# The first two batches' projections in another order, and the last batch of a fused attention block cut into six parts by query tile

## The diff under test

The start: in step 0 TensorE turns the normalised batch 1 (`turn_normed(1)`) ahead of the two `turn_normed0`, whose results now lie in the two halves of psP and are evicted by one instruction of ScalarE (`turned0_first`), after `turned(1)`. The projections of batch 1 use psQ, which no longer holds a `turn_normed0` result. The statistics of batches 2 and 3 move to step 1, their normalisations, turns and evictions one step later, and so do `add_biases` and `weigh_bias`; `differences(0)` moves to step 0.

The end: only the first 12 steps (`WHOLE_GROUPS`) keep the old form. Batch 3 is six parts: parts 0 to 3 hold one group each with its second query tile (four heads by 256 keys), parts 4 and 5 two groups each with the first query tile. A part has two units to turn and exponentiate, and three areas of scores are used in turn, where there were two. The second query tile's values are weighed while parts 3 and 5 are under way; each query tile then has its own output projection, statistics, MLP and store, the second tile first, and TensorE's work for batch 2 stands between theirs. The four `keep_warm` matmuls of the end are gone. In the last part VectorE makes the fourth head's scores anew with the maximum taken off.

```diff
+PARTS = 6
+PART_UNITS = 2
+QUERY_ORDER = (1, 0)
...
-THIRD_BY_VECTOR = (1, 4, 8, 11, 12)
+THIRD_BY_VECTOR = (1, 4, 8, 11)
...
-HOLD_PRODUCTS = 4
...
+        def part_tiles(m):
+            if m < GROUPS:
+                return [(m, 1, slice(0, SEQ))]
+            first = 2 * (m - GROUPS)
+            return [(first + w, 0, slice(w * TILE, (w + 1) * TILE)) for w in range(2)]
+        def part_score(m):
+            flat = score[:].rearrange("p a g s -> p (a g s)")
+            size = GROUP * SEQ
+            return flat[:, m % 3 * size:(m % 3 + 1) * size].rearrange("p (g s) -> p g s", g=GROUP)
+        def part_prob(m, i):
+            n = PART_UNITS * m + i
+            return prob[:, n // UNITS, n % UNITS]
...
-        XN0_BANK = ["psP", "psQ", "psP", "psP"]
+        XN0_BANK = ["psP", "psP", "psP", "psP"]
...
+            def part_less_max(m):
+                pool.wait_ge(s_pmax, GROUP * m + 2)
+                for grp, t, keys in part_tiles(m):
+                    rows = part_score(m)[:, 0:2, keys]
+                    n = head_index(grp, 0)
+                    top = negmax[:, n:n + 2, t].unsqueeze(2).to_broadcast(list(rows.shape))
+                    ins = nc.gpsimd.tensor_tensor(rows, top, rows, ALU.subtract)
+                ins.then_inc(s_pless01, 1)
...
+                    differences(0)
+                if s == 1:
                     power(2, BATCHES, 3)
-                if s == 1:
+                if s == 2:
                     norm0(2)
                     norm0(3)
-                if s == 2:
-                    differences(0)
+                if s == 3:
                     keys_apart(1)
...
+            part_less_max(0)
+            without_down(1)
+            finish(0)
+            part_less_max(1)
+            residual(LATE)
+            part_less_max(2)
+            finish(1)
+            part_less_max(3)
             power2(LATE)
+            part_less_max(4)
+            part_less_max(5)
             norm2(LATE)
             residual(LAST)
             without_down(LATE)
-            power2(LAST)
-            pool.wait_ge(s_xh2, LAST + TT)
+            for k, t in enumerate(QUERY_ORDER):
+                tile_power(k, t)
             without_down(LAST)
             finish(LATE)
...
+            def turned0_first():
+                act.wait_ge(s_fill, 2)
+                act.wait_ge(s_xn0ps, 2)
+                nc.scalar.activation(xn0T[:, 0:2, 1:SEQ + 1], bank["psP"][:].rearrange("p (b n) -> p b n", b=2),
+                                     ACT.Copy).then_inc(s_xn0T, 2)
...
+            def part_less_max(m, j):
+                act.wait_ge(s_pmax, GROUP * m + j + 1)
+                for grp, t, keys in part_tiles(m):
+                    rows = part_score(m)[:, j, keys]
+                    n = head_index(grp, j)
+                    ins = nc.scalar.activation(rows, rows, ACT.Identity, scale=-1.0, bias=negmax[:, n, t:t + 1])
+                ins.then_inc(s_pless23, 1)
+            def part_exponentiate(m, i):
+                act.wait_ge(s_pturned, PART_UNITS * m + i + 1)
+                act.wait_ge(s_pv, (WHOLE_GROUPS - HELD + (PART_UNITS * m + i) // UNITS) // 2 + 1)
+                nc.scalar.activation(part_prob(m, i), bank[f"psB{i}"][:], ACT.Exp).then_inc(s_pprob, 1)
...
-                    turned0(0)
                     turned(1)
-                    turned0(1)
...
+            g = WHOLE_GROUPS - 1
+            tanh_r(1)
+            take_middle(1)
+            exponentiate(g, 0)
+            exponentiate(g, 1)
+            part_less_max(0, 2)
+            hidden(1, 0)
+            exponentiate(g, 2)
+            part_less_max(0, 3)
+            hidden(1, 1)
+            for m in range(1, PARTS - 1):
+                part_exponentiate(m - 1, 0)
+                part_exponentiate(m - 1, 1)
+                part_less_max(m, 2)
+                part_less_max(m, 3)
+                if m == 1:
+                    tanh_y(1)
+            m = PARTS - 1
+            part_exponentiate(m - 1, 0)
+            part_exponentiate(m - 1, 1)
+            part_less_max(m, 2)
+            part_exponentiate(m, 0)
+            part_exponentiate(m, 1)
             take_middle(LATE)
             hidden(LATE, 0)
             hidden(LATE, 1)
...
+            def part_row_max(m, j):
+                if m == 0:
+                    dve.wait_ge(s_turned, UNITS * (WHOLE_GROUPS - 1))
+                elif m < 3:
+                    dve.wait_ge(s_turned, UNITS * WHOLE_GROUPS)
+                else:
+                    dve.wait_ge(s_pturned, PART_UNITS * (m - 2))
+                dve.wait_ge(s_part, GROUP * m + j + 1)
+                for grp, t, keys in part_tiles(m):
+                    ins = nc.vector.tensor_tensor_reduce(
+                        out=part_score(m)[:, j, keys], in0=bank[f"psS{j}"][:, keys], in1=part_rel(grp, j, t),
+                        scale=-1.0, scalar=-MASKED, op0=ALU.add, op1=ALU.min,
+                        accum_out=negmax[:, head_index(grp, j), t:t + 1])
+                ins.then_inc(s_pmax, 1)
...
+            def tile_heads(k, t):
+                blocks = slice(t * TILE // SQUARE, (t + 1) * TILE // SQUARE)
+                dve.wait_ge(s_tpv, 2 * k + 2)
+                nc.vector.transpose(heads[:, k].rearrange("p n i g w -> p (n i g w)"),
+                                    bank["psQ"][:, 0:SEQ]).then_inc(s_theads, 1)
+                dve.wait_ge(s_theads, k + 1)
+                nc.vector.reciprocal(rsum[:, k], heads[:, k, :, 1, :, 0]).then_inc(s_trsum, 1)
+                dve.wait_ge(s_trsum, k + 1)
+                nc.vector.tensor_tensor(
+                    on[:, blocks].rearrange("p n u g w -> p (n u) g w"), heads[:, k, :, 0],
+                    rsum[:, k].unsqueeze(3).to_broadcast([128, SEQ // SQUARE, 2, HEAD_DIM]), ALU.mult).then_inc(s_ton, 1)
+                dve.wait_ge(s_ton, k + 1)
+                dve.wait_ge(s_attps, LAST)
+                nc.vector.transpose(onT[:, t * TILE:(t + 1) * TILE],
+                                    on[:, blocks].rearrange("p n u g w -> p (n u g w)")).then_inc(s_tonT, 1)
+            def tile_stats(k, t):
+                dve.wait_ge(s_tatt, k + 1)
+                dve.wait_ge(s_xb, BATCHES)
+                dve.wait_ge(s_x1b, LAST - 1)
+                nc.vector.tensor_tensor(x1[:, LAST % 2, t], bank[TILE_ATTEND_BANK[t]][:, 0:EMB], xb[:, t],
+                                        ALU.add).then_inc(s_tx1, 1)
+                dve.wait_ge(s_tx1, k + 1)
+                nc.vector.bn_stats(stats2[:, t], x1[:, LAST % 2, t]).then_inc(s_tst, 1)
+                dve.wait_ge(s_xh2, LAST)
+                dve.wait_ge(s_tst, k + 1)
+                nc.vector.bn_aggr(mv2[:, t], stats2[:, t]).then_inc(s_tmv, 1)
+                dve.wait_ge(s_tmv, k + 1)
+                nc.vector.tensor_scalar(lnb[:, 0, t:t + 1], mv2[:, t, 1:2], EPS, None, ALU.add).then_inc(s_tvar, 1)
+            def tile_norm(k, t):
+                dve.wait_ge(s_tln, k + 1)
                 dve.wait_ge(s_x2Tps, LAST)
-                for t in range(TT):
-                    nc.vector.tensor_scalar(xh2[:, t], x1[:, LAST % 2, t], mv2[:, t, 0:1], lnb[:, 1, t:t + 1],
-                                            ALU.subtract, ALU.mult).then_inc(s_xh2, 1)
+                nc.vector.tensor_scalar(xh2[:, t], x1[:, LAST % 2, t], mv2[:, t, 0:1], lnb[:, 1, t:t + 1],
+                                        ALU.subtract, ALU.mult).then_inc(s_txh, 1)
...
-                if s == 0:
+                if s == 1:
                     for b in range(2, BATCHES):
                         token_stats(b)
                     for b in range(2, BATCHES):
                         token_means(b)
                     norm_args(2, BATCHES)
-                if s == 1:
+                if s == 2:
                     dve.wait_ge(s_rstd, 4)
                     norm1(2)
-                if s == 2:
-                    add_biases()
-                    norm1(3)
                 if s == 3:
                     mix(0, xkT, C_MK, s_xk, s_kps)
+                    norm1(3)
                     mix(0, xrT, C_MR, s_xr, s_rps)
+                    add_biases()
...
+            for m in range(PARTS):
+                for j in range(GROUP):
+                    part_row_max(m, j)
+                if m == 0:
                     product(1)
-                if s == 15:
+                if m == 1:
+                    turn_heads(LATE, 1)
+                    normalise(LATE, 1)
+                    turn_back(LATE)
+                    gate_down(1)
+                if m == 2:
                     gates(1)
-            turn_heads(LAST, 1)
-            normalise(LAST, 1)
-            turn_back(LAST)
-            middle_stats(LAST)
-            last_norm2()
+                if m == 3:
+                    middle_stats(LATE)
+            part_less_max(PARTS - 1, 3)
+            tile_heads(0, QUERY_ORDER[0])
+            tile_stats(0, QUERY_ORDER[0])
+            tile_heads(1, QUERY_ORDER[1])
```

(188 more changed lines are left out.)

163 lines of the change are left out of this document (65 added, 98 removed).

## The program it belongs to

```python
# x: (32, 256, 128), 16 heads of 8
xn = _layernorm(x)
# attention block on xn
y = layernorm(xn, ln1_g, ln1_b)
q, k, v = split(y @ in_proj_w.T + in_proj_b)
attn = softmax(q @ k.T / sqrt(8) + causal_rel_pos)   # (16, 256, 256) per batch
x1 = xn + (attn @ v) @ out_w.T + out_b
s = x1 + relu(layernorm(x1, ln2_g, ln2_b) @ w1.T + b1) @ w2.T + b2     # hidden 512
# gate on xn, with xp = xn moved down by one token
r = sigmoid((mu_r * xn + (1 - mu_r) * xp) @ W_r.T)
k = (mu_k * xn + (1 - mu_k) * xp) @ W_k.T
out = x + s * silu(r * (relu(k) ** 2 @ W_v.T))
```

## The kernel as it stood

| | |
|---|---|
| median of 3 runs | 101.34 us (100.79 to 103.73) |
| the profiled execution's own time | 101.6 us |
| its span, slowest core | 99.8 us |
| spans of the eight cores | 98.0 to 99.8 us |
| mean granted clock | 0.983 on core 7, 1.0 on the seven others |
| busy PE, DVE, ACT, POOL | 90.6, 74.7, 65.3, 67.0 us |

### One profiled run, no edit

How to read it: one execution, slowest core, us unless ns; L and a number is a source line. 1 busy time by engine, 2 the same in 40 slices (tenths; PEclk the granted TensorE clock), 3 DMA queues, 4 the chain that set the end, 5 groups by cost and what they waited for, 6 DMA issues and landing times.

```text
span 99.8 us, 2787 instructions; the slowest of 8 cores (98.0 to 99.8 us)
## 1 busy us (share of the span) xinstructions
PE 90.6 (91%) x933; PEld 67.4 (68%) x933; DVE 74.7 (75%) x383; ACT 65.3 (65%) x149; POOL 67.0 (67%) x93
## 2 busy tenths in 40 slices
PE   5957869899999999999999999999999996999790
PEld 2325448586776779777676896888698664787680
DVE  4474688899996858999999788775886697066261
ACT  5023286799986976878978784679573996660520
POOL 7568568979624668894888697729860968922920
PEclk9997599999999999999999999999999999999999
DMA  2988994000000000000000000000010010000011
GB/s 55 154 162 264 334 358 202 9 0 0 0 3 7 0 0 3 7 0 0 3 7 0 0 0 10 0 0 0 24 35 0 0 56 0 7 3 0 0 53 53
DMA packets 3214, 4.51 MB, mean 45 GB/s; under 512 B 256, under 2 KB 2432, under 8 KB 3200
## 3 DMA queue, kind: packets, MB, share of 16 engines
q1 hardware_dynamic: 3200, 4.34, 15.3%
HBM read 3.81 MB, written 0.52 MB: 43 GB/s over the span
## 4 chain that ended last, share of the span: by engine, by line
PE 65%; DVE 19%; ACT 5%; issue 5%; DMA 3%; POOL 1%; ACTq 0%; POOLq 0%; DVEq 0%
PE psB L878 17%; DVE score L692 11%; PE psQ L1008 9%; PE psS L969 7%; PE psS L966 6%; PE psP L1047 6%; DMA xin<-in_x 3%; PE psS L1038 2%; ACT prob L514 2%; PE psQ L1038 2%; PE psP L1038 2%; PE psS L1062 2%; PE psB L913 2%; PE psP L878 1%; DVE score L704 1%
## 5 line engine op out<-in xcount | busy, mean ns | idle before, releaser
L692 DVE CUSTOM_DVE_ANT_0 score<-psS,relA 128x128 f32<-128x128 f32 (+1 forms) x128 | 36.9, 352 | 9.1 <-PE psS L969 9.1
L344 POOL TENSOR_TENSOR score<-negmax,score 128x256 f32<-128x256 f32 (+2 forms) x34 | 26.1, 789 | 16.2 <-DVE negmax L692 16.2
L514 ACT ACTIVATE prob<-psB 128x512 f32<-128x512 f32 x48 | 27.0, 594 | 11.4 <-PE psB L878 11.0
L878 PE MATMUL psB<-cst,score 128*128 128x128 f32 x192 | 28.0, 280 | 1.3 <-ACT prob L514 0.9
L878 PEld LDWEIGHTS psB<-cst,score 128*128 128x128 f32 x192 | 20.7, 141 | 9.5 <-issue 5.6
L506 ACT ACTIVATE score<-score,negmax 128x128 f32<-128x128 f32 (+1 forms) x54 | 20.9, 452 | 2.8 <-DVE negmax L692 2.8
L1008 PE MATMUL psQ<-prob,vst 128*32 128x256 f32 (+1 forms) x256 | 12.1, 329 | 0.0
L969 PE MATMUL psS<-kM,qT 32*128 32x256 f32 x128 | 11.4, 397 | 0.0
L966 PE MATMUL psS<-kM,qT 32*128 32x128 f32 x128 | 10.1, 332 | 1.4 <-DVE score L704 0.7
L692 DVE DVE_READ_ACCUMULATOR2_ANT negmax<- 128x1 f32 x128 | 10.4, 82 | 0.0
L1008 PEld LDWEIGHTS psQ<-prob,vst 128*32 128x32 f32 x256 | 7.2, 109 | 4.1 <-issue 1.3
(11 more groups left out here) (129 smaller groups left out, 140.8 us busy)
## 6 DMA issues: line engine op xcount, KB each, us to landing
relA<-in_rel_qk SPq DMA_DIRECT2D x4, 512.0 KB, 9.3
cst<-in_consts SPq DMA_DIRECT2D x1, 704.0 KB, 10.0
xin<-in_x SPq DMA_DIRECT2D x4, 128.0 KB, 6.0
out<-yo SPq DMA_DIRECT2D x3, 128.0 KB, 1.9
cst<-in_consts SPq DMA_DIRECT2D x1, 256.0 KB, 8.8
cst<-in_consts SPq DMA_DIRECT2D x1, 200.5 KB, 3.9
out<-yo SPq DMA_DIRECT2D x2, 64.0 KB, 1.6
```

Of the source, the lines that this page charges most:

```text
L344: ins = nc.gpsimd.tensor_tensor(rows, top, rows, ALU.subtract)
L514: nc.scalar.activation(prob[:, g % HELD, i], bank[f"psB{i % 2}"][:], ACT.Exp).then_inc(s_prob, 1)
L692: ins = nc.vector.tensor_tensor_reduce(out=score[:, g % 2, j, keys], in0=bank[f"psS{j}"][:, keys], in1=relA[:, n % HEADS, SEQ - (t + 1) * ...
L878: return nc.tensor.transpose(dst, src, ident)
```

## Expected

The prediction took two bounds: TensorE's wait for an eviction at the start and TensorE's work at the end. Gains of 0.7 and 1.0 us, 1.7 us together, took 101.3 us to 99.6 us, range 98.0 to 101.0 us.

## On the chip

Change in run time: +2.5%.

| | before | after |
|---|---|---|
| median of 6 runs | 103.44 us (100.79 to 105.27) | 103.25 us (103.02 to 103.84) |
| ratio to before, 95% interval | | 1.0247 (1.0205 to 1.0289) |
| profiled spans of the eight cores | 98.0 to 99.8 us | 99.9 to 101.1 us |
| busy PE, DVE, ACT, POOL, slowest core | 90.6, 74.7, 65.3, 67.0 us | 90.8, 77.1, 65.3, 67.2 us |

The change makes the kernel about 2.5% slower. The two medians hide it, because most of the runs of before were disturbed ones, which the ratio leaves out.

What follows compares the result with a forecast made beforehand.

Steps and rivals of the forecast that it cites:

- That the projection of batch 1 begins earlier: Start: with its turn placed first, batch 1's projection should begin about 12.1 instead of 13.25, some 1.1 us sooner.
- That 0.7 us of it is kept: Start: of the 1.1 us from the earlier projection, 0.7 us remains, since VectorE is nearly full.
- the statistics had filled a wait of VectorE in step 0: Start: statistics of batches 2 and 3 ran in step 0 while VectorE would otherwise have waited; they move to step 1.
- step 1 has no free time: Start: VectorE has no free time for the moved statistics, read from 9.93 of 10 us busy at 20 to 30 us.
- only the idle time it loses counts: Start: with VectorE full, the gain is only the idle time VectorE loses; the start was put at 0.7 us.
- That the end gains 1.0 us: Last batch: useless matmuls dropped and weighing moved ahead, less new waits, gain 1.0 us.
- 0.9 us of matmuls without a use: End: removing TensorE's matmuls that only keep it warm, 0.86 us in the profile, gains about 0.9 us.
- 0.6 us of weighing moved ahead: End: two thirds of the last batch's weighing moves ahead of the last exponential, where TensorE idles, gaining 0.6 us.
- 0.5 us of new waits: End: finer parts wait on VectorE and the last tile's chain has less TensorE work to hide behind, costing 0.5 us.
- The way to the other side: Six parts: TensorE waits 0.5 us in each for maxima or a free bank, 3 us in all, 102.6 us; chance 0.08.

Runs made afterwards that it cites:

- the end alone: Kernel before with only its last batch put into the six parts, first steps kept as before: 104.12 us median of 4 runs, against 103.13 us of before.

## Review

### Why the prediction was wrong

The forecast was 99.6 us, faster by 1.7 us: 0.7 us from the start and 1.0 us from the end. Measured were 103.25 us, outside the range of 98.0 to 101.0 us, and a ratio of 1.0247: slower where faster was expected.

The numbers below are of cores whose TensorE kept its full clock, unless another is named. Those spanned 98.6 us before and 100.65 us after. Since each core's course shifts with the arrival of one transfer, the finer measure is the time from VectorE's first maxima of step 1 to its last instruction, which repeats within 0.25 us: 82.00 us before, 84.47 us after, so 2.47 us more.

**Main cause: the moved statistics and what hangs on them.** With the new first steps and the old last batch that time was 84.29 us, 2.29 of the 2.47 us. With the statistics of batches 2 and 3, everything behind them and the masked keys of batch 1 moved back one step, the token differences in their old place too, and all else of the change kept, the same time was 82.18 us, and the cores spanned 98.6 us as before. The loss is thus made by moving that group of work. Two parts of it are measured: moving only the masked keys of batch 1 to a place where GpSimd waits brought back 1.02 us; moving only the statistics and their power back brought 0.81 us. About 0.46 us is left, which goes away when the whole group goes back; which of its members holds it, or whether the two parts add up at all, was not tried.

**That the projection of batch 1 begins earlier: right.** On core 4, at full clock, it began at 10.94 us where it had been 11.72 us. It was sized at 1.1 us from a core at a lowered clock and measured 0.78 us.

**That 0.7 us of it is kept: the step that failed.** The forecast said that the statistics had filled a wait of VectorE in step 0, that step 1 has no free time, and that "only the idle time it loses counts". A gain from earlier projections supposes that the wait is one for TensorE's scores. On the core it read, with its clock lowered, it was: behind the statistics VectorE waited 0.74 us for them.

```profile
15.35 0.29 DVE L692 CUSTOM_DVE_ANT_0 score<-psS,relA 128x128 f32<-128x128 f32 x1 [0.74 <-PE psS L969]
```

On a core at full clock (core 0) it was not:

```profile
13.87 0.29 DVE L692 CUSTOM_DVE_ANT_0 score<-psS,relA 128x128 f32<-128x128 f32 x1 [0.40 <-DMA relA<-in_rel_qk]
```

The maxima of step 1 also need a transfer, the relative positions of group 1, and it lands no earlier: VectorE began those maxima at 13.67 to 14.06 us before, at 13.06 to 14.28 us after, and on four cores of before it already waited 0.3 to 0.4 us for the transfer behind its statistics. After the change VectorE idled 2.00 us on core 4 where the statistics had stood. The order of the projections and the single eviction, left in by themselves beside the new end, are worth 0.0 us (82.18 us with them, 82.20 us without; spans of 98.6 and 98.65 us). And that step 1 has no free time was read from a row of 20 to 30 us, which holds steps 2 to 4.

**What the forecast left out: the chain on GpSimd.** It counted VectorE's time alone. But the power of the statistics (1.64 us) went from 13.74 to 18.67 us on GpSimd, in front of the subtraction of step 2's maxima, and the masked keys of batch 1, which the change also put behind the subtraction of step 3's maxima, went from 21.67 to 25.19 us. Their new place does most of that: with the statistics and the power alone back they still came at 24.22 us. TensorE then waited 1.15 us for them at step 4, and they ran over one of VectorE's multiplications, 1.86 us where 0.59 us had been. Step 4's scores began 12.9 us after the step 1 maxima, where it had been 10.8 to 10.9 us; those 2 us were never made up, as TensorE is busy nearly without a gap from there on (49.87 of the 50 us from 30 to 80 us on core 4, 49.66 before).

**That the end gains 1.0 us: wrong in size, it loses 0.2 us.** With the last batch in six parts and the old first steps the time from the step 1 maxima on was 82.20 against 82.00 us, the span 98.65 against 98.6 us. Its terms were 0.9 us of matmuls without a use and 0.6 us of weighing moved ahead, less 0.5 us of new waits. Behind the turn of batch 2's normalised rows VectorE's last instruction begins 11.2 us later where it was 12.1 us, 0.9 us less. That is the size forecast for the matmuls without a use alone, but it is made up otherwise: from start to start on TensorE they give 0.9 us and the shorter weighing 0.4 us, and finer pieces and their waits take 0.4 us back. TensorE's end (core 4, the end alone):

```profile
79.33 1.71 PE L1222 MATMUL psS<-kM,qT 32*128 32x128 f32 x16
80.98 1.08 PE L1253 MATMUL psQ<-prob,vst 128*32 128x128 f32 x32
...
84.44 0.63 PE L1036 MATMUL psB<-cst,score 128*128 128x128 f32 x4 [0.46 <-issue]
84.91 0.38 PE L1036 MATMUL psP<-cst,xh 128*128 128x128 f32 x2
...
92.84 1.13 PE L1274 MATMUL psS<-xmT,cst 128*128 128x128 f32 x8 [0.70 <-ACT xmT L611]
```

and the same end before:

```profile
79.18 1.51 PE L1008 MATMUL psQ<-prob,vst 128*32 128x256 f32 x32
80.62 0.66 PE L878 MATMUL psB<-cst,score 128*128 128x128 f32 x4
81.96 1.09 PE L878 MATMUL psB<-cst,score 128*128 128x128 f32 x8 [0.69 <-ACT prob L514]
...
83.80 0.38 PE L878 MATMUL psP<-cst,xh 128*128 128x128 f32 x2
...
90.13 0.81 PE L887 MATMUL psS<-idle 128*128 128x512 bf16 x3
```

But that turn itself comes at 84.91 us where it was 83.80 us, 1.1 us later. The weighing was not removed but moved: three portions of 1.08 us replace two of 1.51 us, of which one had stood before the turn already, and two of the three stand before it now, about 0.6 us more there. The forecast took that place to be idle. The rest, about 0.5 us, is new waiting: the last part's scores take 1.71 us where the same scores of the part before took 0.73 us, and TensorE stands still for 0.46 us before the last unit. So two terms were mis-sized: the weighing, counted as a gain of 0.6 us, costs 0.6 us less 0.4 us, and the new waits, counted as 0.5 us, come to about 0.9 us. The guess that batch 2's statistics cause it was tested and is wrong: moved behind the next maxima, they made the end 0.4 us longer.

**The way to the other side** (TensorE waiting 0.5 us in each of the six parts, 102.6 us) comes nearer to the measured time but is not what happened: the parts cost 0.2 us in sum.

### What to carry to other kernels

Before work is taken out of an engine's wait, ask what ends that wait: if it is a transfer, an earlier operand from another engine will not end it, and the work then needs a place where nothing is free. Follow moved work through every engine's fixed order to the last thing that hangs on it, here the masked keys behind one more subtraction on GpSimd and the scores of step 4 behind them: the loss was in what was queued there too (1.02 us of it came back when the masked keys alone were moved), not only in the statistics' own 1.4 us on VectorE. And work put ahead of a wait is a gain only if the engine is idle at the place where it goes.

### What the runs showed of the hardware that was not expected

- An instruction of VectorE that is held up by GpSimd shows as a long instruction, not as idle time. The product of `heads` and `rsum`, both in SBUF, took 0.29 us with GpSimd idle (the masked keys moved to step 1), 0.59 us before the change, when it began 0.4 us before the end of a GpSimd subtraction, and 1.86 us (25.38 to 27.24 us) when GpSimd made masked keys from 25.19 to 27.09 us: it ended 0.15 us after them. With the statistics and the power alone back it took 1.44 us and ended at 26.26 us, again 0.15 us after the masked keys. A multiplication that begins while GpSimd works on is thus charged for GpSimd's rest. The maxima, which read one input from PSUM, kept their 0.29 us beside GpSimd. The Trainium skill, page "SBUF — State Buffer", section "Who interferes with whom", says that a VectorE instruction with two SBUF inputs contends with a GpSimd instruction that reads SBUF, and that issue order decides which of the two blocks. The trace agrees: GpSimd's masked keys began 0.19 us ahead of the multiplication, and it was VectorE that waited. So a busy share of VectorE near 100% may hold more than a microsecond of waiting.
- A core whose TensorE clock was lowered (mean 0.98 over its span) spanned 100.95 us in the kernel before (14 such cores), where a core at full clock took 98.6 us, but 101.2 us in the changed kernel (5 cores), where it was 100.65 us: 2.3 us against 0.6 us. In the profile of before the lowered stretch lies between 8 and 13 us, with a granted clock of 0.50, which is 1.2 GHz, from 9 to 12 us, ahead of the transfer that the changed kernel waits for longest; that this wait is what hides the clock there is a reading, not shown.
- The same transfer of relative positions ended the wait of VectorE anywhere from 13.06 to 14.28 us on seven of the eight cores of one execution of the changed kernel (on the eighth TensorE's scores ended it, at 13.24 us), and the end of each core followed it: from there on all eight took 84.35 to 84.49 us.
